# Transformer block on eight cores: a written order and four token tiles at the opening, and the peer tokens normalised feature-major on GpSimd

## What was changed

1. The opening (own tiles, first 12 weight units, first 16 up-projection groups) has another, explicit order on every engine, with four token buffers instead of two, transposes spread over seven PSUM banks instead of two, and the first three weight units (not four) used for the first 512 tokens before the second 512. GpSimd asks for the first weights only when token tiles 1, 2 and 3 have landed.
2. The magnitudes of the first four weight units are taken by ScalarE (`Abs`, to bf16) and summed by 16 accumulating matmuls with a bf16 matrix of ones, not by VectorE's reduction.
3. The peer tokens are no longer normalised, transposed and split in units 8 to 15. Their statistics are taken in units 12 to 19; two small matmuls a tile with diagonal matrices (`dg`) spread scale and shift over the partitions (`rnb`). A feature-major copy of the raw peer tokens (`xpt`, laid out on the host) is loaded in eight pieces, and GpSimd normalises each piece, takes the rests and the four sums (units 24 to 73); ScalarE makes the high parts.
4. The block sums of the own tokens move to units 76 to 114.

The diff, cut to its core (the orders of the calls are shown in part; the square and copy steps are those of before):

```diff
+NPS = 4
+NE = 3
...
-            out += [(0, i, 0) for i in range(4)] + [(0, i, 1) for i in range(4)]
-            out += [(0, i, t) for i in range(4, 8) for t in range(2)]
+            out += [(0, i, 0) for i in range(NE)] + [(0, i, 1) for i in range(NE)]
+            out += [(0, i, t) for i in range(NE, 8) for t in range(2)]
...
-    xt = [at(f"xt{i}", [C], F32, M0 + 8192 * i) for i in range(2)]
-    bnc = at("bnc", [2, 16, 256], BF16, M0 + 16384)
+    xt = [at(f"xt{i}", [C], F32, M0 + 8192 * i) for i in range(4)]
+    ab = [at(f"ab{i}", [2048], BF16, F0 + 155136 + 4096 * i) for i in range(2)]
+    rnb = at("rnb", [2, 2, 512], F32, M0 + 16384)
+    dg = at("dg", [2, 2, 128], F32, M0 + 24576)
+    xin = [at(f"xin{i}", [4, 512], F32, M0 + 8192 * i) for i in range(2)]
...
-    LNP = {8 + i: 8 + i for i in range(8)}
-    BGF = {20 + 6 * b: b for b in range(16)}
-    BGH = {21 + 6 * b: b for b in range(16)}
-    BGL = {22 + 6 * b: b for b in range(16)}
+    STU = {12 + i: 8 + i for i in range(8)}
+    PJ = {24 + 6 * j: j for j in range(8)}
+    BGF = {76 + 5 * b: b for b in range(8)}
+    BGS = {77 + 5 * b: b for b in range(8)}
+    BGH = {78 + 5 * b: b for b in range(8)}
+    BGL = {79 + 5 * b: b for b in range(8)}
...
+        m = 4 * t + q
+        return (3, 4, 6, 7, 0, 1, 2)[m % 7] if m < 16 else (3, 4, 6, 7)[q]
...
             def load_x(t):
-                if t >= 2:
-                    e.wait_ge(s_lnt, 4 * (t - 1))
-                e.dma_start(out=xt[t % 2][:], in_=xd[t, :, :]).then_inc(s_x[t % 2], 16)
+                if 4 <= t < 8:
+                    e.wait_ge(s_lnt, 4 * (t - 3))
+                if t == 8:
+                    e.wait_ge(s_lnt, 32)
+                if t >= 10:
+                    e.wait_ge(s_mv, t - 1)
+                b = t % 4 if t < 8 else t % 2
...
-            def store_peer(q):
-                e.wait_ge(s_lnl, 4 * (10 + 2 * q))
-                half, part = divmod(q, 2)
-                for f in range(2):
-                    for k in range(2):
-                        e.dma_start(out=xop[1, 2 * half + f, :, :, k, 256 * part:256 * part + 256],
-                                    in_=bnc[:, k, 8 * f:8 * f + 8, :]).then_inc(s_pst, 16)
...
+            def load_xin(j):
+                if j < 2:
+                    e.wait_ge(s_mv, 16)
+                else:
+                    e.wait_ge(s_pw, 7 * (j - 1))
+                e.dma_start(out=xin[j % 2][:].rearrange("p o t -> p (o t)"), in_=xpt[j, :, :]
+                            ).then_inc(s_xi[j % 2], 16)
+            def store_raw(j):
+                e.wait_ge(s_pw, 7 * j + 3)
+                e.dma_start(out=xop[1, 0:2, :, j, :, :].rearrange("o p h t -> p o (h t)"),
+                            in_=bgo[:, 0:2, :, :].rearrange("p o h t -> p o (h t)")).then_inc(s_bgs, 16)
+                e.dma_start(out=xop[1, 3, :, j, :, :].rearrange("p h t -> p (h t)"),
+                            in_=bgo[:, 2, :, :].rearrange("p h t -> p (h t)")).then_inc(s_bgs, 16)
+            def store_sum(blk, j):
+                e.dma_start(out=xop[blk, 4:8, :, j, :, :].rearrange("o p h t -> p o (h t)"),
+                            in_=bgo[:].rearrange("p o h t -> p o (h t)")).then_inc(s_bgs, 16)
...
+            for j in range(8):
+                if j == 7:
+                    load_bgx(0)
+                store_raw(j)
+                e.wait_ge(s_pw, 7 * j + 7)
+                store_sum(1, j)
+                if j < 6:
+                    load_xin(j + 2)
...
+            def norm(j, qs):
+                x = xin[j % 2]
+                if j < 2:
+                    e.wait_ge(s_rnb, 2)
+                e.wait_ge(s_xi[j % 2], 16 * (j // 2 + 1))
+                for q in qs:
+                    e.tensor_tensor(x[:, q, :], x[:, q, :], rnb[:, q // 2, 0, :], ALU.mult).then_inc(s_pn, 1)
+                for k, q in enumerate(qs):
+                    e.wait_ge(s_pn, 12 * j + 2 * qs[0] + k + 1)
+                    e.tensor_tensor(x[:, q, :], x[:, q, :], rnb[:, q // 2, 1, :], ALU.add).then_inc(s_pn, 1)
+            def lows_raw(j):
+                e.wait_ge(s_ph, 2 * j + 1)
+                for i, o in enumerate((0, 1, 3)):
+                    e.tensor_tensor(bgo[:, i, 1, :], xin[j % 2][:, o, :], bgo[:, i, 0, :], ALU.subtract
+                                    ).then_inc(s_pw, 1)
+            def sums_peer(j):
+                x = xin[j % 2]
+                f0, f1, f2, f3 = (x[:, o, :] for o in (0, 2, 3, 1))
+                e.wait_ge(s_pn, 12 * j + 8)
+                e.wait_ge(s_pw, 7 * j + 3)
+                e.tensor_tensor(f2, f2, f1, ALU.add).then_inc(s_pn, 1)
+                e.tensor_tensor(f1, f0, f1, ALU.subtract).then_inc(s_pn, 1)
+                e.wait_ge(s_pn, 12 * j + 10)
+                e.tensor_tensor(f0, f2, f0, ALU.subtract).then_inc(s_pn, 1)
+                e.wait_ge(s_pn, 12 * j + 11)
+                e.tensor_tensor(f3, f3, f0, ALU.subtract).then_inc(s_pn, 1)
+            def lows_peer(j):
+                x = xin[j % 2]
+                e.wait_ge(s_ph, 2 * j + 2)
+                for i, o in enumerate((3, 0, 2, 1)):
+                    e.tensor_tensor(bgo[:, i, 1, :], x[:, o, :], bgo[:, i, 0, :], ALU.subtract
+                                    ).then_inc(s_pw, 1)
+            def join(b):
...
+            for u, t in ((0, 1), (1, 2), (2, 3), (3, 3)):
+                e.wait_ge(s_x[t], 16)
                 load_raw(u)
-            for n in range(4):
+            load_raw(4)
+            load_raw(5)
+            load_raw(6)
+            add_q(0)
...
+                if u in PJ:
+                    norm(PJ[u], (0, 1))
+                if u - 7 in PJ:
+                    lows_peer(PJ[u - 7])
+                if u - 2 in PJ:
+                    norm(PJ[u - 2], (2, 3))
+                if u - 4 in PJ:
+                    lows_raw(PJ[u - 4])
+                if u - 5 in PJ:
+                    sums_peer(PJ[u - 5])
...
+            def spread(t):
+                e.wait_ge(s_dg, t - 7)
+                if t == 12:
+                    e.wait_ge(s_rnb, 1)
+                a = slice(128 * (t % 4), 128 * (t % 4) + 128)
+                e.matmul(pb[6][:, a], ct[:, 2, :], dg[:, t % 2, 0, :], start=True, stop=True)
+                e.matmul(pb[7][:, a], ct[:, 2, :], dg[:, t % 2, 1, :], start=True, stop=True
+                         ).then_inc(s_bc, 1)
             def group_sums(u):
                 if u >= NUNIT:
                     return
-                e.wait_ge(s_red, u + 1)
                 if u >= 1:
                     e.wait_ge(s_sc, u)
                 a, n = quarters(u)
+                if u < NPS:
+                    if u == 0:
+                        e.wait_ge(s_bo, 1)
+                    e.wait_ge(s_ab, u + 1)
+                    for k in range(a):
+                        r = e.matmul(pb[5][:, 0:n], bo[:, 0 if is_up(u) else 1, :],
+                                     ab[u % 2][:, n * k:n * k + n], start=(k == 0), stop=(k == a - 1))
+                    r.then_inc(s_bs, 1)
+                    return
...
-                        if k in (0, 2) and u in LNP:
-                            transposes(LNP[u], range(k, k + 2))
...
+            def diagonals(t):
+                b = t % 4
+                if t >= 10:
+                    e.wait_ge(s_bc, t - 9)
+                e.drain()
+                e.tensor_scalar(dg[:, t % 2, 0, :], ct[:, 3, :], rs[:, b, :], None, ALU.mult)
+                e.tensor_scalar(dg[:, t % 2, 1, :], ct[:, 3, :], nb[:, b, :], None, ALU.mult
+                                ).then_inc(s_dg, 1)
...
             stats(1)
             scale(1)
             low(0)
-            reduce(0)
             stats(2)
             scale(2)
+            stats(3)
+            stats(4)
+            scale(3)
             low(1)
+            scale(4)
+            stats(5)
+            low(2)
+            low(3)
             ternary(0)
-            stats(3)
-            scale(3)
-            low(2)
-            reduce(1)
-            low(3)
+            scale(5)
...
+            def magnitudes(u):
+                if u >= NPS:
+                    return
+                e.wait_ge(s_raw[u % RR], 16 * (u // RR + 1))
+                if u >= 2:
+                    e.wait_ge(s_bs, u - 1)
+                e.activation(ab[u % 2][:], raw[u % RR][:], ACT.Abs).then_inc(s_ab, 1)
+            def spread_out(h):
+                e.wait_ge(s_bc, 4 * (h + 1))
+                e.copy(rnb[:, h, 0, :], pb[6][:])
+                e.copy(rnb[:, h, 1, :], pb[7][:]).then_inc(s_rnb, 1)
+            def high_raw(j):
+                e.wait_ge(s_pn, 12 * j + 8)
+                if j:
+                    e.wait_ge(s_bgs, 48 * j)
+                for i, o in enumerate((0, 1, 3)):
+                    r = e.copy(bgo[:, i, 0, :], xin[j % 2][:, o, :])
+                r.then_inc(s_ph, 1)
...
```

More of the change, by code:

```diff
@@ L234, in build_program @@
     s_cst = S("s_cst")
-    s_x = [S("s_x0"), S("s_x1")]
+    s_x = [S(f"s_x{i}") for i in range(4)]
```

(217 more changed lines are left out.)

120 lines of the change are left out of this document (56 added, 64 removed).

## The program it belongs to

```python
def _layernorm(x, eps=1e-5):
    return (x - mean(x)) / sqrt(var(x) + eps)          # over the features

def _L0_attn_ref(x, w_qkv, w_proj, b_proj):            # linear attention, heads of 32
    q, k, v = split(x @ w_qkv.T)
    q, k = relu(q), relu(k)
    v_pad = pad(v, one row of ones)
    vk = einsum('bhen,bhdn->bhed', v_pad, k)           # sum over all 2048 tokens
    out = einsum('bhed,bhdn->bhen', vk, q)
    out = out[:, :, :-1] / (out[:, :, -1:] + 1e-15)
    return out @ w_proj.T + b_proj

def _L0_ffn_ref(x, W_fc, W_proj):                      # 2048 -> 8192 -> 2048
    # ternary: groups of 64 weights in bf16; scale = mean(abs), q = clip(round(w/scale), -1, 1)
    h = square(relu(x @ ternary(W_fc).T))
    h = h * rsqrt(mean(h * h) + eps)
    return h @ ternary(W_proj).T

xn = _layernorm(x)
x + _L0_attn_ref(xn, ...) + _L0_ffn_ref(xn, ...)
```

## Baseline

| | value |
|---|---|
| time, median of 3 (range) | 3953.77 us (3950.46 to 3954.71) |
| span of the profiled execution, slowest core | 3948.7 us |
| spans of the eight cores | 3920.9 to 3948.7 us |
| granted TensorE clock, mean by core | 0.978 to 0.983 |
| TensorE busy | 3737.7 us, 95% |
| VectorE busy | 2499.8 us, 63% |
| ScalarE, GpSimd busy | 993.9 us, 993.7 us, 25% each |

### Profiler output for the unedited kernel

The page is one execution under the profiler, slowest core; times in us unless marked ns, Lnnn a source line. Parts: engine busy times, 40 slices in busy tenths (PEclk is TensorE's granted clock), DMA queues, the critical chain, the costliest instruction groups (busy, mean ns, idle before and its releaser), DMA issues.

```text
span 3948.7 us, 49238 instructions; the slowest of 8 cores (3920.9 to 3948.7 us)
## 1 busy us (share of the span) xinstructions
PE 3737.7 (95%) x17732; PEld 1747.1 (44%) x17732; DVE 2499.8 (63%) x2556; ACT 993.9 (25%) x1651; POOL 993.7 (25%) x918
## 2 busy tenths in 40 slices
PE   3788999999999999999999999999999999999879
PEld 2344444444444444444444444444444444444334
DVE  6776776868677786877626543345535544656646
ACT  2333322313222231322222221122122122123111
POOL 0111154444444444444210000000200210212414
PEclk9898999999999999999999999999999999999989
DMA  4536456373655638464564462343443434344655
GB/s 101 153 77 176 89 86 117 65 130 84 110 93 86 107 67 132 90 102 81 137 104 167 169 218 95 142 148 109 142 173 105 157 139 142 139 162 148 230 174 168
DMA packets 144174, 504.75 MB, mean 128 GB/s; under 512 B 12992, under 2 KB 37568, under 8 KB 127040
## 3 DMA queue, kind: packets, MB, share of 16 engines
q1 hardware_dynamic: 86208, 352.68, 26.6%
q0 software_dynamic: 57728, 148.93, 22.6%
HBM read 436.55 MB, written 132.12 MB: 144 GB/s over the span
## 4 chain that ended last, share of the span: by engine, by line
PE 80%; DMA 6%; DVE 4%; DVEq 3%; issue 2%; POOL 2%; ACT 2%; SPq 0%; ACTq 0%; POOLq 0%
PE pb L731 10%; PE pb L732 10%; PE pb L850 10%; PE pb L849 10%; PE pb L851 10%; PE pb L748 8%; PE pb L749 8%; PE pb L853 3%; PE pb L854 3%; PE pb L855 3%; DMA acc<-stg 3%; DMA wr<-wall 1%; PE pb L706 1%; PE pb L718 1%; DVEq L925 1%
## 5 line engine op out<-in xcount | busy, mean ns | idle before, releaser
L748 PE MATMUL pb<-hh,trn 128*128 128x512 bf16 x2048 | 788.8, 385 | 33.7 <-ACT stg L1221 21.7
L749 PE MATMUL pb<-hl,trn 128*128 128x512 bf16 x2048 | 787.7, 385 | 0.0
L731 PE MATMUL pb<-xnh,trn 128*128 128x512 bf16 x2048 | 781.9, 382 | 1.2 <-DVE xnl L884 1.2
L732 PE MATMUL pb<-xnl,trn 128*128 128x512 bf16 x2048 | 781.5, 382 | 0.0
L849 PE MATMUL pb<-wo,xo 128*128 128x512 bf16 x1792 | 679.7, 379 | 4.0 <-DVE wo L981 4.0
L850 PE MATMUL pb<-wo,xo 128*128 128x512 bf16 x1792 | 679.9, 379 | 0.0
L851 PE MATMUL pb<-wo,xo 128*128 128x512 bf16 x1792 | 679.9, 379 | 0.0
L893 DVE TENSOR_REDUCE s<-raw 128x256 f32<-128x2048 bf16 (+1 forms) x128 | 470.4, 3675 | 125.6 <-DMA raw<-w1d 70.3
L853 PE MATMUL pb<-xo,wo 128*128 128x512 bf16 x896 | 345.2, 385 | 46.9 <-DVE wo L981 44.7
L1241 ACT CAST wo<-wr 128x1024 bf16<-128x1024 f32 x192 | 200.7, 1045 | 671.6 <-DVEq L970 229.6
L559 POOL TENSOR_TENSOR gs<-gs,qt 128x512 f32<-128x512 f32 x128 | 193.3, 1512 | 605.4 <-ACT qt L1215 605.1
(11 more groups left out here) (140 smaller groups left out, 4309.2 us busy)
## 6 DMA issues: line engine op xcount, KB each, us to landing
xo<-xop SPq DMA_DIRECT2D x70, 2048.0 KB, 9.8
acc<-stg POOLq DMA_DIRECT2D x256, 256.0 KB, 5.8
wr<-wall SPq DMA_DIRECT2D x32, 2048.0 KB, 15.0
raw<-w1d POOLq DMA_DIRECT2D x64, 512.0 KB, 9.0
raw<-w2d POOLq DMA_DIRECT2D x64, 512.0 KB, 5.9
xo<-aop SPq DMA_DIRECT2D x14, 1536.0 KB, 8.3
xt<-xd SPq DMA_DIRECT2D x16, 1024.0 KB, 6.9
bgx<-xop SPq DMA_DIRECT2D x16, 1024.0 KB, 11.6
```

The lines of the kernel that those rows point to most:

```text
L731: e.matmul(pb[n % 3][:], w[:, k, :], xnh[:, k, t], start=(k == 0), stop=False)
L732: r = e.matmul(pb[n % 3][:], w[:, k, :], xnl[:, k, t], start=False, stop=(k == 15))
L748: e.matmul(pb[3 + k % 2][:], lhs, hh[:, j, t], start=(j == 0), stop=False)
L749: r = e.matmul(pb[3 + k % 2][:], lhs, hl[:, j, t], start=False, stop=(j == 7))
```

## A guess before measuring

TensorE was taken to carry the kernel, without a gap from 416 us on. Gains of 60 and 48 us, together 108 us, less a 10 us charge, led to a forecast of 3854 us, range 3828 to 3892 us.

## On the chip

Change in run time: -3.2%.

The kernel became faster: the ratio to the kernel before is 0.9676 (95% interval 0.966 to 0.9692), which is 3825 us on the 3953.45 us that the kernel before took in all its runs together. The span of the profiled execution fell from 3948.7 to 3822.8 us.

The account below looks back on a forecast made before the run.

Parts of the forecast that it names:

- The peer tokens: Between 236 and 416 us: dropping all eight transposed tiles, with 16 small matmuls (6 us) instead, gains 60 us.
- The opening: Before the down-projections: first up-projection near 55 us instead of 71.1, down-projections from near 193 us, some 48 us earlier.
- The stall of 12 us: In the opening, at the fourth projection, which needs all eight tiles: TensorE stalls about 12 us.
- The charge for GpSimd and ScalarE: 10 us taken off for 56 additional GpSimd passes beside VectorE and ScalarE copies placed between evictions.
- The slow rival: GpSimd's normalisation lags, ScalarE holds back evictions, 15 us in each of eight groups; with poor opening 3965 us; slower 0.04.
- The sum: Gains of 60 us (second stretch) and 48 us (opening) added to 108 us together.

## Afterwards

### Why the prediction was right in direction and fell short in size

**The main cause.** The change made the kernel 128 us faster because TensorE stands still far less in what were the first 420 us and makes half as many transposes: the new opening keeps it fed, and the peer tokens need no transposes, and so no waits for the banks that these write to. In the kernel before, 122.7 us of its idle time ahead of the attention lay before 420 us and 43.9 us behind; in the new one 40.3 us lie before the end of the same work, at 300.6 us. 58.4 us were won before the first down-projection (242.8 to 184.4 us), 61.1 us in the down-projections of the first chunk, where the transposes of the peer tokens were (177.3 to 116.2 us), and 7 us net in the later chunks (slowest core of each kernel; 5 us on the mean of the eight). The attention part did not change (1593.3 and 1593.6 us).

**The peer tokens: predicted 60 us, measured 61.1 us in that stretch.** The step compared 532 matmuls at the later pace, and 6 us for the new small ones, with the 180 us that they took. With the peer part alone the stretch took 115.9 us and the kernel about 3878 us. Before, the stretch had 22.6 us of transposes, 32.0 us of waits behind them, and for the rest slower matmuls: at a granted clock of 0.90 the mean of a down-projection matmul was 403 ns, now it is 383 ns at 0.99. So the mechanism held. That the figure fits so closely is in part luck: the stretch was 177 us long and not 180, and is now 116 us and not 120. What the step left out is VectorE's part in the new path. The 16 new matmuls are 32 rows of some 275 ns; 12 of the rows lie in this stretch and 20 in chunk 1. There TensorE waited 6.6 us, in four waits just ahead of them, for the scales of the weights, which VectorE made late, after the statistics of the peer tiles. Chunk 1 now takes 237 us, where a chunk without waits takes 226 us.

**The opening: predicted 48 us, measured 58.4 us.** The first up-projection was put at 55 us and came at 51.3 us; the 16 up-projections were put at 138 us with their stalls and took 133.1 us; and the old opening, read as 241 us long, was 242.8 us. These are the 10 us. The stall of 12 us that was expected at the fourth projection was 3.2 us; another, of 5.5 us, came just before the down-projections. The mechanism was right, the size was not. VectorE's queue does pace the new opening: with the magnitudes back on VectorE (14.6 us) the first down-projection came 14.1 us later. What the prediction did not price was the banks: seven in place of two are worth about 21 us here (transposes waiting for VectorE's rests: 51.3 us before, 10.7 us now, 32.0 us on two banks). Asking for the weights later is worth 2 to 4 us. If these parts simply add up, the other 20 us belong to the four token buffers, the order and the clock, which weren't separated. TensorE's clock was 0.88 of full over the 16 up-projections before and 0.97 after; before, they were interrupted by waits.

**The charge for GpSimd and ScalarE: predicted 10 us lost, measured 7 us gained in the later chunks.** This is the step that failed, and with the opening it put the true time just outside the range. It failed twice. The prediction took from one window of 100 us that TensorE works without a gap from 416 us on, so that nothing could be gained there; but on the slowest core TensorE stood still for 43.9 us between 420 and 2355 us, and on every core it waited 4.0 us for a rest in chunk 2 and again in chunk 5. And it priced GpSimd's passes by their number, and ScalarE's new copies with them; the chunks from 1 on hold 56 more passes, and chunks 2 to 7 took 12.1 us less. No loss by the ways that it named shows: TensorE's waits for the rests `hl` behind chunk 0 fell from 8.8 to 1.0 us, its waits for evictions from 21.7 to 20.0 us, and ScalarE waited for GpSimd nowhere behind 400 us (cores 2, 3 and 6). The loss that there was came by the way told above: VectorE was late in chunk 1.

The gain comes from where the passes stand. Before the change eight block-sum passes stood in a row, and in chunk 2 they fell beside VectorE's work for the first down-projection: a rest of 0.69 us took 1.75 us, a ternary pass of 1.23 us took 2.2 us, and TensorE waited 4.0 us for that rest; later in the chunk it waited 1.2 us more, since GpSimd issued the store of an evicted result only after its eight passes. Chunks 2 and 5 took 233.4 us on a core whose other chunks needed 226.3 to 228.1 us. The change splits the eight into fours. With only that split undone, and the instructions of every other engine the same and in the same order, a chunk took 233.6 us again, both waits were back (4.0 and 1.3 us), and in the profiled executions cores 0 to 3 ended 7.5 us later on average. That their number counts as well is likely but not separated: with 88 passes more, put straight behind existing ones so that the rows grew too, the kernel took 99 to 108 us longer.

The Trainium skill, SBUF — State Buffer, section "SBUF: two separate sides", says that VectorE and GpSimd take one pair of SBUF ports as an exclusive lock, among others when a VectorE operation has two SBUF inputs and GpSimd reads SBUF. The trace agrees: the `pos`, `neg` and `hl` passes have two SBUF inputs and come out at 1.75 to 2.3 us beside GpSimd's, against 0.69 and 1.23 us alone. With the 88 passes doubled the mean of the rest `hl` rose from 1022 to 1338 ns and that of the last ternary pass from 1225 to 1550 ns in one chunk, and VectorE waited 161.7 us for weights instead of 99.3 us. Which share of the 99 to 108 us is the longer passes and which the later loads and stores was not separated.

**The slow rival.** The prediction feared that GpSimd's normalisation falls behind, so that ScalarE, waiting for it, holds back evictions. It did not come: on the cores that were read ScalarE waited for GpSimd nowhere. What is real, and was there in the kernel before too, is a shorter way: GpSimd issues the stores of evicted results itself, and late when passes stand before them (TensorE waited 1.2 us for it in chunk 2). The 3965 us put on this rival are the whole gain of 108 us less eight times 15 us, so the poor opening that it names is not in it. The forecast itself is 2 us off its sum: 3953.8 less 108 plus 10 is 3856 us, and not 3854.

**The sum.** Adding the two gains was almost right but hid that they aren't independent. The opening alone gave only about 26 us (7 to 45): TensorE reached the down-projections at 184 us as in the full change, but then waited up to 14.5 us for the first peer tile, since VectorE came to its statistics only after a ternary pass, and the stretch took 191 to 197 us where it had taken 177 to 179. The peer part alone gave about 76 us; together they gave 128. The sum of the prediction holds only for both parts together, and neither it nor what was expected of the two halves saw that. That VectorE's order is the reason is read from the chain; it wasn't tried by itself.

### What to carry to other kernels

Don't price work on GpSimd by its number of passes alone: look at what VectorE does at that moment and what GpSimd must issue next. The same passes in eights instead of fours cost 7 us in one chunk, and 88 more behind existing ones about 100 us, on an engine that was 27% busy. Before you rule out a gain in a stretch, add up the waits over all of it: the 100 us that were read had none, the 1935 us around them had 44 us of idle time. An earlier start is kept only if the engine that feeds the next stretch has a lead too; run the halves of a change alone before you book their gains one by one. Where transposes wait for the engines that empty their PSUM bank, more banks can be worth more than less work for those engines (21 us against 14 us here).

### What the runs showed of the hardware

A bf16 reduction of 128x2048 elements on VectorE took 3.69 us, the elementwise passes over as many elements 1.23 us undisturbed. The Trainium skill, VectorE: DVE Perf Modes, section "The perf-mode tier table (the rule you actually need)", lists the elementwise operation on two tensors at twice the rate of the reduction and at 1224 ns for 2048 elements; the trace agrees on the pass (1225 ns), and finds the reduction, which reads here with a stride, three times as long and not twice. ScalarE's pass over the same elements took 1.92 us, so moving four of the reductions to it and to TensorE cost ScalarE 7.6 us and saved VectorE 14.6 us.

How much a pass on GpSimd depends on its neighbours was larger than expected: the third and fourth block-sum passes averaged 1.87 and 1.85 us before the change and, for the own tokens, 1.27 us after it, with the same shapes.
